# A perceiver layer with routed experts: key and value projections first, Wo loaded one unit later, shared pieces moved behind the first expert tile

### Which function is being tuned?

```python
x = x + xattn(layernorm(x), ctx[:, :T])      # 16 heads of 32, causal, softmax, then Wo and bo
x = x + recurrence(layernorm(x))             # Win, Wout scaled by their largest singular value, Wp, gated scan
x = x + ffn(layernorm(x))                    # shared SwiGLU for all tokens + top-1 of 32 routed SwiGLU experts
# B, T, D = 2, 512, 512; H = 16; E = 32 experts; I = 1024; float32
```

### What does the change do?

At the start, Wk and the first half of the context are loaded ahead of x, Wv ahead of Wq; TensorE does the first key projection and the first value product before the transposes of the normalised x. The four stores of unit 0's parts are all issued before its stacks are loaded, and WinT, WoutT and the second half of the context are loaded behind them. The two casts for the Gram products move from ahead of the steps into steps 0 and 4 of unit 0 on ScalarE. The table for the square root is loaded ahead of the data. bo is added in two parts. The wait for the third Gram product and the load of Wo stand behind unit 3's stacks. Of the three trailing shared pieces two go behind the first expert tile, which then has three; one trails. The eight semaphores of the scatter are one.

```diff
-        EARLY, TRAIL = 1, 3
-        PER_TILE = [1, 0, 2, 2, 1, 0, 0, 0, 2, 2, 1, 0, 0, 0, 1, 0, 1, 0, 1, 1, 0, 1, 0, 1, 1, 1, 2, 1, 2, 1, 2, 1, 0, 0]
+        EARLY, TRAIL = 1, 1
+        PER_TILE = [3, 0, 2, 2, 1, 0, 0, 0, 2, 2, 1, 0, 0, 0, 1, 0, 1, 0, 1, 1, 0, 1, 0, 1, 1, 1, 2, 1, 2, 1, 2, 1, 0, 0]
...
+            sp.dma_start(wk_s, rows_of(Wk, D)).then_inc(ld_wk, 16)
+            load_half(cT[:, :, 0:T], ctx[:, :, 0:T], 0, ld_ctx)
             load_half(xres[:, 0:NT // 2, :], xrows[:, 0:NT // 2, :], 0, ld_x)
             sp.dma_start(consts[:, :], consts_in).then_inc(ld_const, 16)
-            sp.dma_start(wk_s, rows_of(Wk, D)).then_inc(ld_wk, 16)
-            load_half(cT[:, :, 0:T], ctx[:, :, 0:T], 0, ld_ctx)
-            sp.dma_start(cols[:, :], cols_in).then_inc(ld_bias, 16)
+            sp.dma_start(cols[:, :], cols_in).then_inc(ld_const, 16)
+            sp.dma_start(wv_s, rows_of(Wv, D)).then_inc(ld_wv, 16)
             sp.dma_start(wq_s, rows_of(Wq, D)).then_inc(ld_wq, 16)
-            sp.dma_start(wv_s, rows_of(Wv, D)).then_inc(ld_wv, 16)
             sp.dma_start(rows[:, :, :], rows_in).then_inc(ld_bias, 16)
+            store_parts(0, 0)
             load_half(xres[:, NT // 2:NT, :], xrows[:, NT // 2:NT, :], 1, ld_x)
-            sp.dma_start(spare, rows_of(WinT, NCH)).then_inc(ld_spec, 16)
-            sp.dma_start(oT[:, :, T:TOK], rows_of(WoutT, D)).then_inc(ld_spec, 16)
+            store_parts(0, 1)
+            load_stack(0, 0)
+            load_stack(0, 1)
+            sp.dma_start(spare, rows_of(WinT, NCH)).then_inc(ld_spec[0], 16)
+            sp.dma_start(oT[:, :, T:TOK], rows_of(WoutT, D)).then_inc(ld_spec[1], 16)
...
-            for u in range(len(UNITS)):
-                for i, name in enumerate("kq"):
...
-                if u == 2:
+            for u in range(1, len(UNITS)):
+                for i in range(2):
+                    store_parts(u, i)
+                    load_stack(u, i)
+                if u == 3:
 
                     sp.wait_ge(sp_mm, 3 * KD)
                     sp.dma_start(wo_s, rows_of(Wo, D)).then_inc(ld_wo, 16)
...
             for v in range(len(STEPS)):
                 exps(v)
+                if v in (0, PER_UNIT // 2):
+                    gram_source(v // (PER_UNIT // 2))
...
-            pe.wait_ge(ld_const, 16)
-            for t in range(NT // 2):
-                transpose_tile(0, t)
             pe.wait_ge(ld_wk, 16)
             pe.wait_ge(ld_ctx[0], 16)
             project(0, 0)
+            pe.wait_ge(ld_wv, 16)
+            values_of(0)
+            pe.wait_ge(ld_const, 32)
+            for t in range(NT // 2):
+                transpose_tile(0, t)
             pe.wait_ge(ld_wq, 16)
             pe.wait_ge(ln_xT, NT // 2)
             project(0, 1)
-            pe.wait_ge(ld_wv, 16)
-            values_of(0)
             values_of(1)
             project(1, 0)
+            values_of(2)
+            values_of(3)
             for t in range(NT // 2, NT):
                 transpose_tile(0, t)
-            values_of(2)
-            values_of(3)
```

More of the change, by code:

```diff
@@ L192, in perceiver_layer @@
         ld_x, ld_ctx = ([sem(f"{n}{b}") for b in range(B)] for n in ("ld_x", "ld_ctx"))
-        ld_spec, ld_const, ld_bias, ld_wk, ld_wv, ld_wq, ld_wo, ld_rec, ld_gw = (
-            sem(n) for n in ("ld_spec", "ld_const", "ld_bias", "ld_wk", "ld_wv", "ld_wq", "ld_wo", "ld_rec", "ld_gw"))
+        ld_spec = [sem(f"ld_spec{m}") for m in range(2)]
+        ld_const, ld_bias, ld_wk, ld_wv, ld_wq, ld_wo, ld_rec, ld_gw = (
+            sem(n) for n in ("ld_const", "ld_bias", "ld_wk", "ld_wv", "ld_wq", "ld_wo", "ld_rec", "ld_gw"))
         ld_gate, ld_up, ld_down = ([sem(f"{n}{j}") for j in range(2)] for n in ("ld_gate", "ld_up", "ld_down"))
@@ L218, in perceiver_layer @@
         ro_mm, ro_x = sem("ro_mm"), sem("ro_x")
+        x_bo, root_ready = sem("x_bo"), sem("root_ready")
         rt_lgT, rt_lgs, rt_lg, rt_oh, rt_rank, rt_max, rt_sig, rt_slot, rt_xs, rt_tab = (
@@ L222, in perceiver_layer @@
                              "rt_tab"))
-        sc_done = [sem(f"sc_done{t}") for t in range(NT)]
+        sc_done = sem("sc_done")
         ld_shared, ys_filled = sem("ld_shared"), sem("ys_filled")
@@ L275, in ln_bank @@
         def ln_bank(n, t):
-            return t % 4 if n == 0 and t < NT // 2 else t % 2
+            return (0, 1, 4, 5)[t] if n == 0 and t < NT // 2 else t % 2
         NB = NCH // P
@@ L326, in load_half, with store_parts, load_stack @@
                 sp.dma_start(dst, src).then_inc(done[b], 16)
+            def store_parts(u, i):
+                sp.wait_ge(kq_lo, 2 * u + i + 1)
+                if u >= 2:
+                    sp.wait_ge(at_s, PER_UNIT * (u - 1))
+                for part, sfx in enumerate(("hi", "lo")):
+                    sp.dma_start(kq_parts[u % 2, i, part, :, :, :].rearrange("h d n -> (h d) n"),
+                                 parts[f"{'kq'[i]}_{sfx}"].bitcast(f32)).then_inc(kq_st, 16)
+            def load_stack(u, i):
+                sp.wait_ge(kq_st, 64 if u == 0 else 32 * (2 * u + i + 1))
+                dst = (kst, qst)[i][u % 2]
+                for g in range(4):
+                    part = g % 2 if i == 0 else g // 2
+                    sp.dma_start(dst[HD * g:HD * g + HD, :, :].bitcast(f32),
+                                 kq_parts[u % 2, i, part, :, :, :].rearrange("h d n -> d h n")).then_inc(kq_ld[u % 2], 16)
@@ L402, in _ @@
                     if p == FIXED and part == 2:
-                        for t in range(NT):
-                            sp.wait_ge(sc_done[t], 16)
+                        sp.wait_ge(sc_done, 16 * NT)
                         load_expert(slice(1, 2), 1, 2)
@@ L441, in _ @@
                                     pattern=[[1, P]], channel_multiplier=-1).then_inc(ready_c, 1)
-            pool.wait_ge(ld_const, 16)
+            pool.wait_ge(ld_const, 32)
             nc.gpsimd.tensor_copy(identb[:, :], ident).then_inc(consts_b, 1)
@@ L457, in _ @@
                     xs_sorted[:, :], bass.IndirectOffsetOnAxis(ap=slot[:, t:t + 1], axis=0), xsc[t], None,
-                ).then_inc(sc_done[t], 16)
-            for t in range(NT):
-                pool.wait_ge(sc_done[t], 16)
+                ).then_inc(sc_done, 16)
+            pool.wait_ge(sc_done, 16 * NT)
             for i in range(1, GROUPS):
@@ L510, in upper_part @@
                 if u:
-                    act.wait_ge(kq_st, 32 * (n - 1))
+                    act.wait_ge(kq_st, 64 if n == 2 else 32 * (n - 1))
                 nc.scalar.activation(parts[("k_hi", "q_hi")[i]], ps[:, kq_bank(u, i), :], ACT.Identity,
@@ L515, in _ @@
             act.wait_ge(zeroed, 1)
+            nc.scalar.activation(spec[:, 5:6], eps[:, 2:3], ACT.Sqrt).then_inc(root_ready, 1)
+            act.wait_ge(ld_const, 32)
+            upper_part(0, 0)
             layernorm_root(0, 0)
@@ L518, in _, with gram_source @@
                 transposed_out(0, t)
-            act.wait_ge(ld_bias, 32)
-            upper_part(0, 0)
             upper_part(0, 1)
+            upper_part(1, 0)
             layernorm_root(0, 1)
-            upper_part(1, 0)
             for t in range(NT // 2, NT):
                 transposed_out(0, t)
-            act.wait_ge(ld_spec, 32)
-            nc.scalar.copy(spare_r, spare).then_inc(sp_conv, 1)
-            nc.scalar.copy(oR[:, :, T:TOK], oT[:, :, T:TOK]).then_inc(sp_conv, 1)
             nc.scalar.activation(spec[:, 8:9], cols[:, COL_LG:COL_LG + 1], ACT.Exp).then_inc(lg_exp, 1)
+            def gram_source(m):
+                act.wait_ge(ld_spec[m], 16)
+                src, dst = ((spare, spare_r), (oT[:, :, T:TOK], oR[:, :, T:TOK]))[m]
+                nc.scalar.copy(dst, src).then_inc(sp_conv, 1)
             def gram_out(u, r):
@@ L782, in add_bv, with add_bo @@
                 nc.vector.tensor_tensor(vv[:, t, :], ps[:, bank, :], rows[:, 0, :], ALU.add).then_inc(v_out, 1)
[L784 to L794, removed]
-            lower_part(0, 0)
+            def add_bo(t):
+                nc.vector.tensor_tensor(xres[:, t, :], xres[:, t, :], rows[:, 1, :], ALU.add).then_inc(x_bo, 1)
+            dve.wait_ge(ld_x[0], 16)
+            for t in range(NT // 2):
+                layernorm_stats(t, t == NT // 2 - 1)
+            dve.wait_ge(ld_const, 32)
+            lower_part(0, 0)
+            layernorm_scale(0, 0)
+            for t in range(NT // 2):
+                layernorm_apply(0, t)
+            dve.wait_ge(ld_bias, 16)
+            add_bv(0, 2)
             lower_part(0, 1)
-            normalised(1)
-            add_bv(0, 2)
+            dve.wait_ge(ld_x[1], 16)
+            for t in range(NT // 2, NT):
+                layernorm_stats(t, t == NT - 1)
             add_bv(1, 3)
             lower_part(1, 0)
[L802 to L805, removed]
+            layernorm_scale(0, 1)
+            for t in range(NT // 2, NT):
+                layernorm_apply(0, t)
             add_bv(2, 4)
+            dve.wait_ge(ln_xn, NT // 2)
```

(10 more changed lines are left out.)

### Where does the old version spend its time?

The page is one execution under the profiler, slowest core; times in us unless marked ns, Lnnn a source line. Parts: engine busy times, 40 slices in busy tenths (PEclk is TensorE's granted clock), DMA queues, the critical chain, the costliest instruction groups (busy, mean ns, idle before and its releaser), DMA issues.

```text
span 992.0 us, 15239 instructions
## 1 busy us (share of the span) xinstructions
PE 894.0 (90%) x6184; PEld 507.5 (51%) x6184; DVE 364.0 (37%) x780; ACT 290.0 (29%) x613; POOL 39.6 (4%) x50
## 2 busy tenths in 40 slices
PE   4899949999899999797968999999989999998995
PEld 3455526555654444346436646645445444665663
DVE  2666626776743665577511011011111111101014
ACT  2455515566625577634100110011100101000000
POOL 0000000000000000000300000000000000000005
PEclk9999969999999999899979999999999999999998
DMA  9734244445990000333599999999999999999965
GB/s 361 226 82 128 65 128 107 128 128 140 406 378 1 0 1 0 147 146 131 228 383 427 424 426 400 425 426 375 428 427 427 422 429 427 426 426 429 425 286 170
DMA packets 46329, 271.33 MB, mean 274 GB/s; under 512 B 6192, under 2 KB 10800, under 8 KB 32560
## 3 DMA queue, kind: packets, MB, share of 16 engines
q1 hardware_dynamic: 38064, 259.55, 66.5%
q0 software_dynamic: 2240, 7.34, 2.1%
q10 hardware_dynamic: 5952, 3.41, 1.1%
HBM read 246.17 MB, written 24.12 MB: 272 GB/s over the span
## 4 chain that ended last, share of the span: by engine, by line
PE 56%; DMA 19%; DVE 13%; ACT 6%; issue 2%; SPq 2%; POOL 1%; DVEq 0%; ACTq 0%; POOLq 0%
DMA ring<-in_ru 14%; PE ps L1533 12%; PE ps L1462 8%; PE ps L1548 7%; PE ps L1223 5%; PE ps L1448 4%; PE ps L1195 3%; PE ps L1260 3%; PE ps L1292 3%; PE ps L1308 2%; PE ps L1272 2%; DMA qst<-kq_parts 2%; DMA kq_parts<-k_lo 2%; PE ps L1324 1%; DMA kq_parts<-q_lo 1%
## 5 line engine op out<-in xcount | busy, mean ns | idle before, releaser
L1533 PE MATMUL ps<-ring,xeT 128*32 128x256 f32 (+1 forms) x1600 | 196.2, 470 | 12.4 <-DMA ring<-in_ru 7.5
L1533 PEld LDWEIGHTS ps<-ring,xeT 128*32 128x32 f32 (+1 forms) x1600 | 70.1, 122 | 109.5 <-issue 82.8
L1462 PE MATMUL ps<-xT,w_shared 128*128 128x256 f32 x512 | 116.7, 381 | 0.0
L1462 PEld LDWEIGHTS ps<-xT,w_shared 128*128 128x128 f32 x512 | 97.7, 191 | 26.3 <-issue 14.1
L1548 PE MATMUL ps<-ring,heT 128*32 128x128 f32 (+1 forms) x1600 | 96.8, 312 | 0.5 <-DVE heT L1146 0.5
L1057 DVE TENSOR_TENSOR rows<-zero,ps 128x256 f32<-128x256 f32 x32 | 13.5, 421 | 210.7 <-ACT zero L656 210.7
L1195 PE MATMUL ps<-xT,wp_s 128*128 128x512 f32 x192 | 83.3, 592 | 0.8 <-ACT xT L502 0.8
L1548 PEld LDWEIGHTS ps<-ring,heT 128*32 128x32 f32 (+1 forms) x1600 | 68.4, 120 | 29.3 <-issue 8.7
L816 DVE TENSOR_REDUCE mx<-ps 128x2 f32<-128x256 f32 (+3 forms) x64 | 52.6, 822 | 71.9 <-PE ps L1275 71.8
L1272 PE MATMUL ps<-kst,qst 128*128 128x128 f32 (+3 forms) x128 | 53.4, 477 | 20.3 <-DMA qst<-kq_parts 19.1
L561 ACT ACTIVATE pr<-ps,nmx 128x128 f32<-128x128 f32 (+3 forms) x128 | 66.8, 533 | 13.0 <-DVE nmx L817 13.0
(11 more groups left out here) (209 smaller groups left out, 1003.7 us busy)
## 6 DMA issues: line engine op xcount, KB each, us to landing
ring<-in_rg SPq DMA_DIRECT2D x32, 2048.0 KB, 16.3
ring<-in_ru SPq DMA_DIRECT2D x32, 2048.0 KB, 21.0
ring<-in_rd SPq DMA_DIRECT2D x32, 2048.0 KB, 12.7
kst<-kq_parts SPq DMA_DIRECT2D x32, 256.0 KB, 4.6
qst<-kq_parts SPq DMA_DIRECT2D x32, 256.0 KB, 4.1
xs_sorted<-zero SPq DMA_DIRECT2D x22, 256.0 KB, 4.5
wp_s<-in_WpT SPq DMA_DIRECT2D x1, 3072.0 KB, 11.0
xe<-xs_sorted POOLq DMA_DIRECT2D x12, 256.0 KB, 8.5
```

What stands on the lines that cost most here:

```text
L1462: last = mm(ps[:, up_bank(m), 256 * half:256 * half + 256], w[:, k, c * P:(c + 1) * P], xT[:, k, tokens], start=(k == 0), stop=(k == KD - 1))
L1533: last = mm(ps[g * size:(g + 1) * size, bank, 0:width], xeT[:, k, r:r + size], w[:, k, g * width:(g + 1) * width], start=(k == 0), stop=(k ...
```

### How fast was the old version?

| what | before |
|---|---|
| time, median of 3 runs | 995.8 us (995.78 to 996.36) |
| the profiled execution: its time, its span | 993.61 us, 992.0 us |
| TensorE busy | 894.0 us (90% of the span) |
| TensorE's first matmul | 12.50 us into the span, 12.50 us idle before it |
| the first load, 1 MB of x | issued at 0.92 us, followed by the next link of the chain 5.58 us later |
| one attention projection of 8 matmuls at the start | 3.60 to 3.76 us |
| mean granted clock at 508 to 524 us, at 524 to 545 us | 0.79, 1.00 |
| one shared piece, first and second half, then its down product | 3.62 us and 1.98 us |
| DMA share and GB/s at 508 to 524 us | 1.01, 425 |
| the last expert tile's down product | 961.41 to 963.37 us |

### What happened to the run time?

Run time went down by 2.2%.

The kernel after takes 974.1 us (median of 4 runs, 972.9 to 976.0) against 995.8 us (median of 4, 995.1 to 996.4) for the kernel before: a ratio of 0.9782 with a 95% interval of 0.9767 to 0.9797, 21.7 us off. The profiled executions differ by a little less: 993.61 and 974.69 us, spans of 992.0 and 973.0 us.

A forecast was written before the change was run, and what follows sets the result against it. Attention was taken as bound by TensorE except where a unit's stacks come late. The terms 17.2 + 1.5 + 1 = 19.7 us off 995.8 gave about 976 us, 80% between 971 and 983.

The forecast's parts named there:

- Attention loses 17 us in two units, and all of it comes back: Attention, 94.24 to 165.72 us: two units take 71.48 us, 17.2 too many; all 17 expected back.
- Wo came in time: Attention: with its load one unit later, Wo is still more than half a unit ahead of its first use.
- Cause of the late stacks: Attention: the load of Wo; the sync queue waits for the third Gram product, issuing unit 3's stores only at about 117.7.
- The start gains 3 us at the first scores: Start of the kernel: first score at about 42 in place of 44.9, 3 us.
- TensorE began: Start: TensorE begins at about 9 us in place of 12.5, needing two loads of 1 MB and not x with its layernorm.
- The forecast wait of 2 us for Wv: Start: after beginning at about 9 us, TensorE waits some 2 us for Wv, then does the rest without gaps.
- Half of that gain is lost to the two casts now inside the steps: Start: two casts of 1.9 us delay the first exponentials; half of the 3 us gain is lost, 1.5 us.
- The shared pieces, two moved from behind the last expert tile to behind the first, net 1 us: First expert tile and tail: two pieces, 11.2 us, fill 8.4 us of idle time; with the tail's gain, net 1 us.
- The tail won 2.6 us, not 2: End of the kernel: 2 us of the three adds' 7.85 come off; GpSimd's gathers and adds still set the tail.
- The clock stayed up behind the pieces: Behind the first expert tile: with two more pieces filling TensorE's idle 8.4 us, the clock stays up.
- The pieces ran over: Behind the first expert tile: the two pieces run over by 3 us, of which 1.8 vanish in the next wait for weights.
- one large term: Attention: the 17.2 us expected back with Wo one unit later.

### Why the prediction came out right, and which of its terms were mis-sized

The main cause of the 21.7 us is the place of one wait in the sync engine's program. In the kernel before, the queue waits for the third Gram product (to overwrite its input with Wo) before it issues the stores of unit 3's keys and queries. In the profile of before, TensorE then idles 14.82 us for unit 3's scores. With only that wait and load moved behind unit 3's stacks the kernel took 978.2 us against 996.0: 17.8 us less by the medians and 16.4 by the ratio of all runs (14.4 to 18.4), of the 21.7.

Point by point:

- Attention loses 17 us in two units, and all of it comes back: held. The forecast was 17.2 us, from the distance of the projections in the trace before (71.48 us for two units in place of 54.24). The trace after has 54.27; by time it is 16.4 us (14.4 to 18.4) with that line alone moved. Wo came in time, as forecast: its load was issued at 114.06 us, landed 7.3 us later and was first used at 164.0. Of the 17.2, 14.8 were idle and the rest work at the lower clock behind the idle time.
- Cause of the late stacks: held, and sharper than forecast, which named the wait and the load together. With the wait left and only the 1 MB transfer moved, 3.1 us came off and TensorE still idled 11.75 us. So the wait made up 13 to 15 us, the transfer 3.
- The start gains 3 us at the first scores: held, 3.3 us (44.89 to 41.56). TensorE began at 8.73 us where about 9 was said. The forecast wait of 2 us for Wv didn't show as one, because the first projection took 5.99 us and not 3.6, until 14.72 us; Wv landed at about 14.7 (issued at 3.95, 10.8 us to landing), so the value product began when it was forecast to.
- Half of that gain is lost to the two casts now inside the steps, leaving 1.5 us: this step failed in size. The lead shrank from 3.3 to 3.1 us, so both casts of 1.9 us cost 0.2 us together. With the new start alone the kernel gained 3.1 us (1.4 to 4.7). The first cast delays ScalarE's next exponentials to 45.36 us, but TensorE then has a projection of 3.51 us of its own from 44.38 on, and has little to wait for. The forecast took both casts to delay the first exponentials; in the trace the first runs behind them (at 43.57 us) and the second stands in a later step.
- The shared pieces, two moved from behind the last expert tile to behind the first, net 1 us: with the pieces alone the kernel gained 2.1 us (0.6 to 3.7), so the term was somewhat small, though within the interval. Its parts were off in a way the total hides. The tail won 2.6 us, not 2. The clock stayed up behind the pieces as forecast (1.00 at 488 to 504 us, where before it had read 0.50 at 508 to 514). The pieces ran over as forecast, by 3.5 us, and the next product that waits for weights came only 0.1 us later, counted from the issue of the ring's loads. But the cost was not over with that wait. The ring slot came free later, the weight stream ran at about 180 to 280 GB/s in place of some 430 for 2 to 3 us, and 80 us on TensorE waited 1.9 us for weights and then worked at a lower clock: 3.4 us lost in all in the profiled execution after, and 3.9 in two profiled executions of the pieces alone. With one piece moved in place of two neither the dip nor that wait was there. Two profiled executions of the pieces alone thus show a net loss of about 1 us over the expert stage and the tail, the timed runs a gain of 2.1. Where the timed gain arises is open: the profiled execution of the kernel before (span 992.0 us) is faster than its median run (994.4), and the expert stage alone differs by 1.6 us between profiled executions whose pieces are the same, by whether the clock falls behind one wait near its start.

The forecast of 976 us against 974.1 measured is made of one large term, 0.8 us above what it measured alone, and two small ones, 1.6 and 1.1 us below. Each of the three lies within the interval of its own run. That the sum came within 2 us is owed to the large term, and in part to errors of both signs.

### What carries over to other kernels?

A queue that issues in program order passes each of its waits on to everything behind it. Put a load that must wait for a buffer behind the issues whose data is already there, as late as its own first use allows. Price it by the gap on the bound engine and the slow clock behind the gap. To find such a gap, compare the period of like units along the chain of waits; one unit too long by 17 us stands out where a total of idle time doesn't.

Work moved into an idle gap is free only as far as the gap reaches. What runs over delays the release of buffers, and with a stream that keeps the DMA busy throughout (share 1.00, some 427 GB/s) that comes back later as a wait. And before a trace is used to price a change of 2 us, its execution should be compared with the median run, and the granted clock of the two traces place by place.

### What did the runs show of the hardware that was not expected?

- The vector engine's add of two SBUF tiles took 0.69 us alone and 6.83 us when GpSimd began five adds of its own 0.14 us later; it ended (969.14 us) only after all five (968.58 us). It wasn't held up for one GpSimd instruction but for the run of them. The Trainium skill, "SBUF — State Buffer", section "Who interferes with whom", says that a vector instruction with two SBUF inputs contends with a GpSimd instruction that reads SBUF, because its second input comes through the shared read interface; the trace agrees, with 6.83 us against 0.69. So with two of the three adds out of the way the adds of this engine ended only 1.1 us earlier, counted from the last down product. The rest of the tail's 2.6 us lies behind them, at the stores: before, seven of the eight were issued from 985.44 us on, behind the first of the adds; after, only two were left when the last adds were done, issued at 969.76.
- The first work of TensorE in the span was slow while the granted clock read 1.00. Eight matmuls of a projection took 5.99 us as the first work (5.81 with the new start alone) and 3.60 to 3.76 us later; the first ones took up to 1.19 us each, twice the 0.59 of later ones; the 16 transposes took 3.65 us as the first work (before) and 1.91 us as the third (after), though part of their 3.65 may be the vector engine's pace. No run here says why.
- A wait of nearly the same length can cost nothing behind it or 1.6 us. Ahead of the same product TensorE waited 1.78 us before and 1.81 us with Wo's wait and load moved. The clock stayed at 1.00 in the one and read 0.55 and 0.59 in the other, where the 32 matmuls took 3.49 us in place of 1.93.
